# Normalised rows turned by transposing loads instead of by TensorE, and four PSUM banks for a first layer

## The edit

The rows that `stage_ffn` normalises are stored as rows of a new tensor `xn1_h` [4096 x 1024], straight from `xnb`, which now has four buffers. The loads of a chunk become transposing DMA loads from it. TensorE's transposes, the tensors `pt`, `xs` and `ident`, and VectorE's copies go. The two PSUM banks that `pt` had go to `ph`, which has four. The sum for the second layer's scale is now made in `ph[2]` and `ph[3]`, after the gelus of the first two chunks. At the seam, the store of the last tile is issued ahead of the loads of the residual, VectorE waits for the store of tile 30 ahead of its first decision, and ScalarE for the stores of tiles 28 and 29 ahead of the first activations.

```diff
-    xnb = at("xnb", 2 * D, BF16, 196 * K)
-    xs = at("xs", 2 * D, BF16, 200 * K)
+    xnb = at("xnb", 4 * D, BF16, 196 * K)
-    ph = [es_ps.enter_context(nc.psum_tensor("ff_ph%d" % b, [128, 512], F32)) for b in range(2)]
-    pt = [es_ps.enter_context(nc.psum_tensor("ff_pt%d" % b, [128, 512], F32)) for b in range(2)]
+    ph = [es_ps.enter_context(nc.psum_tensor("ff_ph%d" % b, [128, 512], F32)) for b in range(4)]
...
         def load_xn1(q):
-            for b in range(2):
-                sync.wait_ge(st_n[b], 16 * 2 * (q + 1))
-            sync.dma_start(out=fg_xn[:, (1 - q) * 4096:(2 - q) * 4096].rearrange("p (k t) -> p k t", k=NKT),
-                           in_=xn1_out[:, :, q * 512:(q + 1) * 512]).then_inc(fg_ldxn[q], 16)
+            for b in range(4):
+                sync.wait_ge(st_n[b], 16 * (q + 1))
+            sync.dma_start_transpose(out=fg_xn[:, (1 - q) * 4096:(2 - q) * 4096].rearrange("p (k t) -> p k t", k=NKT),
+                                     in_=xn1_dram[q * 512:(q + 1) * 512, :]).then_inc(fg_ldxn[q], 16)
...
                 j = i - 2
-                sync.wait_ge(dve_t, j + 1)
-                sync.dma_start(out=xn1_out[:, :, j * 128:(j + 1) * 128],
-                               in_=xs[:, (j % 2) * D:(j % 2 + 1) * D].rearrange("p (k t) -> p k t", k=NKT)).then_inc(st_n[j % 2], 16)
+                sync.wait_ge(dve_n, j + 1)
+                sync.dma_start(out=xn1_dram[j * 128:(j + 1) * 128, :],
+                               in_=xnb[:, (j % 4) * D:(j % 4 + 1) * D]).then_inc(st_n[j % 4], 16)
...
-        def turn(i):
...
-            for k in range(NKT):
-                ins = tensor.transpose(dst[:, k * 128:(k + 1) * 128],
-                                       xnb[:, (i % 2) * D + k * 128:(i % 2) * D + (k + 1) * 128], ident[:])
-            ins.then_inc(pe_t, 1)
...
-                if r >= 2:
-                    tensor.wait_ge(act_h, r - 1)
+                if r >= 4:
+                    tensor.wait_ge(act_h, r - 3)
+                if r == 2 * NTT:
+                    tensor.wait_ge(dve_a2, 1)
...
+                elif r == 2:
+                    tensor.wait_ge(att["act_mr"], NCH)
+                    tensor.wait_ge(att["dve_inv"], NCH)
...
-                    if s == 0 and n == 0 and q >= 2:
-                        turn(i - 1)
...
-                if s or q == 1:
-                    turn(i - 1)
...
-        def keep(i):
-            vector.wait_ge(pe_t, i + 1)
-            if i >= 2:
-                vector.wait_ge(st_n[i % 2], 16 * (i // 2))
-            vector.tensor_copy(out=xs[:, (i % 2) * D:(i % 2 + 1) * D], in_=pt[i % 2].bitcast(BF16)[:]).then_inc(dve_t, 1)
...
     def load_xn(sync, q):
         b = q % 2
-        sync.dma_start(
+        sync.dma_start_transpose(
             out=xn[:, (1 - b) * NKT * 512:(2 - b) * NKT * 512].rearrange("p (k t) -> p k t", k=NKT),
-            in_=xn_src[:, :, q * 512:(q + 1) * 512]).then_inc(ld_xn[b], 16)
+            in_=xn1_dram[q * 512:(q + 1) * 512, :]).then_inc(ld_xn[b], 16)
...
+        last = NTT - 1
+        sync.wait_ge(ff["dve_n"], NTT)
+        sync.dma_start(out=xn1_dram[last * 128:(last + 1) * 128, :], in_=ff["xnb"][:, 3 * D:4 * D]).then_inc(ff["st_n"][3], 16)
...
-                else:
-                    scalar.wait_ge(ff["pe_t"], NTT)
+                elif j % 2 == 0:
+                    scalar.wait_ge(ff["st_n"][j // 2], 16 * NCH)
...
-        vector.wait_ge(ff["pe_t"], NTT)
-        vector.wait_ge(ff["st_n"][1], 16 * (NTT // 2 - 1))
-        vector.tensor_copy(out=ff["xs"][:, D:2 * D], in_=ff["pt1"].bitcast(BF16)[:]).then_inc(ff["dve_t"], 1)
-        vector.wait_ge(ff["st_n"][0], 16 * NTT // 2)
+        vector.wait_ge(ff["st_n"][2], 16 * NCH)
```

More of the change, by code:

```diff
@@ L994, in stage_ffn @@
     a2 = at("a2", D, F32, 192 * K)
-    xnb = at("xnb", 2 * D, BF16, 196 * K)
-    xs = at("xs", 2 * D, BF16, 200 * K)
+    xnb = at("xnb", 4 * D, BF16, 196 * K)
     ones = at("ones", 128, F32, 204 * K)
     b1 = at("b1", NTT, F32, 207 * K + 384)
-    ident = at("ident", 128, BF16, 207 * K + 512)
     st = at("st", 2 * 16, F32, 204 * K + 1024)
@@ L1026, in stage_ffn @@
     st_x = [sem("st_x%d" % b) for b in range(4)]
-    st_n = [sem("st_n%d" % b) for b in range(2)]
-    pe_a, pe_h, pe_o, pe_t = sem("pe_a"), sem("pe_h"), sem("pe_o"), sem("pe_t")
+    st_n = [sem("st_n%d" % b) for b in range(4)]
+    pe_a, pe_h, pe_o = sem("pe_a"), sem("pe_h"), sem("pe_o")
     act_s, act_h = sem("act_s"), sem("act_h")
@@ L1031, in stage_ffn @@
     dve_o, dve_x, dve_b, dve_g = sem("dve_o"), sem("dve_x"), sem("dve_b"), sem("dve_g")
-    dve_p, dve_i, dve_n, dve_t, act_q = sem("dve_p"), sem("dve_i"), sem("dve_n"), sem("dve_t"), sem("act_q")
+    dve_p, dve_i, dve_n, act_q = sem("dve_p"), sem("dve_i"), sem("dve_n"), sem("act_q")
     xn_src = xn_dram.rearrange("p (k t) -> p k t", k=NKT)
-    xn1_out = xn1_dram.rearrange("p (k t) -> p k t", k=NKT)
     def sync_prog(sync):
@@ L1048, in load_xn1 @@
         def load_xn1(q):
-            for b in range(2):
-                sync.wait_ge(st_n[b], 16 * 2 * (q + 1))
-            sync.dma_start(out=fg_xn[:, (1 - q) * 4096:(2 - q) * 4096].rearrange("p (k t) -> p k t", k=NKT),
-                           in_=xn1_out[:, :, q * 512:(q + 1) * 512]).then_inc(fg_ldxn[q], 16)
-        sync.dma_start(out=ident[:], in_=d["d_ident"]).then_inc(ld_c, 16)
+            for b in range(4):
+                sync.wait_ge(st_n[b], 16 * (q + 1))
+            sync.dma_start_transpose(out=fg_xn[:, (1 - q) * 4096:(2 - q) * 4096].rearrange("p (k t) -> p k t", k=NKT),
+                                     in_=xn1_dram[q * 512:(q + 1) * 512, :]).then_inc(fg_ldxn[q], 16)
         sync.dma_start(out=b1[:], in_=d["d_b1_col"]).then_inc(ld_c, 16)
@@ L1148, in pe_prog @@
     def pe_prog(tensor):
-        def turn(i):
-            tensor.wait_ge(dve_n, i + 1)
-            if i >= 2:
-                tensor.wait_ge(dve_t, i - 1)
-            else:
-                tensor.wait_ge(dve_a2, 1)
-            dst = pt[i % 2].bitcast(BF16)
-            for k in range(NKT):
-                ins = tensor.transpose(dst[:, k * 128:(k + 1) * 128],
-                                       xnb[:, (i % 2) * D + k * 128:(i % 2) * D + (k + 1) * 128], ident[:])
-            ins.then_inc(pe_t, 1)
         def layer1(q):
@@ L1172, in layer1 @@
                     tensor.wait_ge(att["dve_ct"], NCH - 1)
+                elif r == 2:
+                    tensor.wait_ge(att["act_mr"], NCH)
+                    tensor.wait_ge(att["dve_inv"], NCH)
                 for k in range(NKT):
                     o = c * 4096 + k * 512 + (j % 4) * 128
-                    ins = tensor.matmul(ph[r % 2][:], sw1[:, o:o + 128],
+                    ins = tensor.matmul(ph[r % 4][:], sw1[:, o:o + 128],
                                         xc[:, (1 - q % 2) * 4096 + k * 512:(1 - q % 2) * 4096 + (k + 1) * 512],
@@ L1202, in layer2 @@
                     tensor.wait_ge(dve_2, 8)
-                    tensor.wait_ge(att["act_mr"], NCH)
-                    tensor.wait_ge(att["dve_inv"], NCH)
+                    tensor.wait_ge(act_h, 2 * NTT)
                     for n in range(2):
-                        ins = tensor.matmul(pt[n][:], ones[:], sum2[:, n * 512:(n + 1) * 512], start=True, stop=True)
+                        ins = tensor.matmul(ph[2 + n][:], ones[:], sum2[:, n * 512:(n + 1) * 512], start=True, stop=True)
                     ins.then_inc(pe_a, 1)
-                if s or q == 1:
-                    turn(i - 1)
         layer1(0)
         layer1(1)
-        tensor.wait_ge(ld_c, 32)
         layer2(0)
@@ L1235, in gelu @@
                 scalar.wait_ge(pe_o, 4 * q)
-            scalar.activation(out=hC(q)[:, j * 512:(j + 1) * 512], in_=ph[r % 2][:], func=AF.Gelu,
+            scalar.activation(out=hC(q)[:, j * 512:(j + 1) * 512], in_=ph[r % 4][:], func=AF.Gelu,
                               scale=a1[:, j:j + 1], bias=b1[:, j:j + 1]).then_inc(act_h, 1)
@@ L1263, in act_prog @@
         scalar.activation(out=att["warm"][:], in_=att["epsc"][:, 0:1], func=AF.Gelu)
-        scalar.wait_ge(ld_c, 32)
+        scalar.wait_ge(ld_c, 16)
         scalar.wait_ge(att["dve_a1"], 1)
@@ L1308, in dve_prog @@
         for n in range(2):
-            ins = vector.tensor_scalar(out=a2[:, n * 512:(n + 1) * 512], in0=pt[n][:], scalar1=1.0 / T, scalar2=None, op0=ALU.mult)
+            ins = vector.tensor_scalar(out=a2[:, n * 512:(n + 1) * 512], in0=ph[2 + n][:], scalar1=1.0 / T, scalar2=None, op0=ALU.mult)
         ins.then_inc(dve_a2, 1)
-        def keep(i):
-            vector.wait_ge(pe_t, i + 1)
-            if i >= 2:
-                vector.wait_ge(st_n[i % 2], 16 * (i // 2))
-            vector.tensor_copy(out=xs[:, (i % 2) * D:(i % 2 + 1) * D], in_=pt[i % 2].bitcast(BF16)[:]).then_inc(dve_t, 1)
         def normalize(i):
@@ L1323, in normalize @@
             vector.wait_ge(dve_i, i + 1)
-            if i >= 2:
-                vector.wait_ge(pe_t, i - 1)
```

(29 more changed lines are left out.)

## The computation

```python
xn = layernorm(x)
f = xn @ W + b
x = x + softmax(f @ f.T + distance_bias) @ f \
      + gelu(xn @ binarize(w1).T + b1) @ binarize(w2).T + b2      # the two sign layers
xn = layernorm(x)
v = xn @ Wv.T
x = x + real(cumsum(v * rotors) * conj(rotors)) @ Wo.T \
      + (silu(xn @ W_in.T + b_in) * on_path(xn @ W_in.T + b_in)) @ W_out.T   # 8 trees of depth 7
```

## The kernel as it stood

| | value |
|---|---|
| time, three runs | 2589.54 us median (2527.55, 2589.54, 2904.21) |
| the profiled execution | 2521.82 us, span 2520.3 us on its slowest core |
| spans of the 8 cores | 2505.2 to 2520.3 us, granted TensorE clock 0.996 to 0.999 |
| busy: TensorE matmul, VectorE, ScalarE, GpSimd | 99%, 48%, 29%, 16% |
| the chain that ended last | TensorE 92%, DMA 4%, VectorE 1%, ScalarE 1%, issue 1% |
| of it, `DMA xn1C_h<-ff_xs` | 2% |

### Profiler output for the unedited kernel

How to read it: one execution, slowest core, us unless ns; L and a number is a source line. 1 busy time by engine, 2 the same in 40 slices (tenths; PEclk the granted TensorE clock), 3 DMA queues, 4 the chain that set the end, 5 groups by cost and what they waited for, 6 DMA issues and landing times.

```text
span 2520.3 us, 33917 instructions; the slowest of 8 cores (2505.2 to 2520.3 us)
## 1 busy us (share of the span) xinstructions
PE 2485.9 (99%) x12496; PEld 1171.0 (46%) x12496; DVE 1212.3 (48%) x1407; ACT 741.0 (29%) x1084; POOL 401.3 (16%) x495
## 2 busy tenths in 40 slices
PE   8999999999999999999999999999989999999998
PEld 5554444554444444444444444444434444444443
DVE  5656656334445347233422112130476875677562
ACT  2455456323332137105142221304121122112210
POOL 0111111123457500000001000000011211121000
PEclk9999999999999999999999999999999999999999
DMA  7788869766667575352419132322822111201210
GB/s 213 181 203 203 179 179 289 196 192 184 187 211 211 161 150 101 92 123 72 109 30 179 51 84 60 75 70 65 151 71 84 52 50 67 84 26 68 76 67 34
DMA packets 132129, 307.37 MB, mean 122 GB/s; under 512 B 41728, under 2 KB 70784, under 8 KB 122752
## 3 DMA queue, kind: packets, MB, share of 16 engines
q1 hardware_dynamic: 93376, 189.33, 23.8%
q0 software_dynamic: 36288, 111.68, 21.7%
q10 hardware_dynamic: 2304, 4.20, 0.6%
HBM read 235.97 MB, written 109.05 MB: 137 GB/s over the span
## 4 chain that ended last, share of the span: by engine, by line
PE 92%; DMA 4%; DVE 1%; issue 1%; ACT 1%; POOL 0%; DVEq 0%; SPq 0%; ACTq 0%; POOLq 0%
PE at_fe L551 18%; PE ff_po L1193 17%; PE ff_ph L1175 16%; PE fg_ps L1544 9%; PE at_fe L516 8%; PE fg_po L1562 4%; PE fg_pm L1562 4%; PE at_fe L502 4%; PE fg_ps L1520 3%; PE fg_pm L1569 2%; PE fg_po L1569 2%; DMA xn1C_h<-ff_xs 2%; PE fg_pm L1557 1%; DMA e_h<-at_est 1%; DMA at_xt<-x 1%
## 5 line engine op out<-in xcount | busy, mean ns | idle before, releaser
L1175 PE MATMUL ff_ph<-ff_xc,ff_sw 128*128 128x512 bf16 x2048 | 445.7, 380 | 9.1 <-ACT ff_hC L1236 9.1
L551 PE MATMUL at_fe<-at_fT,at_aT 128*128 128x512 bf16 x2048 | 451.1, 379 | 0.0
L1193 PE MATMUL ff_po<-ff_sw,ff_hC 128*128 128x512 fp8e4 x2048 | 447.2, 379 | 0.3 <-ACT ff_sw L1228 0.3
L1175 PEld LDWEIGHTS ff_ph<-ff_xc,ff_sw 128*128 128x128 fp8e4 x2048 | 199.9, 98 | 252.0 <-issue 14.2
L1193 PEld LDWEIGHTS ff_po<-ff_sw,ff_hC 128*128 128x128 bf16 x2048 | 199.4, 98 | 236.8 <-issue 1.4
L551 PEld LDWEIGHTS at_fe<-at_fT,at_aT 128*128 128x128 bf16 x2048 | 198.6, 98 | 232.5 <-issue 4.0
L1236 ACT ACTIVATE ff_hC<-ff_ph,ff_b,at_a 128x512 bf16<-128x512 f32 x256 | 198.3, 777 | 267.7 <-PE ff_ph L1175 267.5
L516 PE MATMUL at_fe<-at_fC 128*128 128x512 bf16 x1152 | 257.3, 379 | 1.9 <-ACT at_fC L663 1.0
L1544 PE MATMUL fg_ps<-fg_xn,fg_win 128*128 128x512 bf16 x1024 | 232.5, 382 | 0.0
L1629 ACT ACTIVATE fg_acts<-fg_ps,fg_binc 128x512 bf16<-128x512 f32 x128 | 86.9, 687 | 454.1 <-DVE fg_dec L1713 447.1
L516 PEld LDWEIGHTS at_fe<-at_fC 128*128 128x128 bf16 x1152 | 110.6, 98 | 127.3 <-issue 3.8
(11 more groups left out here) (149 smaller groups left out, 2521.5 us busy)
## 6 DMA issues: line engine op xcount, KB each, us to landing
at_ein<-e_h SPq DMA_DIRECT2D x64, 1024.0 KB, 7.8
e_h<-at_est POOLq DMA_DIRECT2D x72, 512.0 KB, 9.5
at_xt<-x SPq DMA_DIRECT2D x32, 512.0 KB, 7.4
x1p_h<-at_xr POOLq DMA_DIRECT2D x32, 512.0 KB, 6.2
ff_xo<-x1p_h SPq DMA_DIRECT2D x32, 512.0 KB, 5.2
ff_xo<-x POOLq DMA_DIRECT2D x32, 512.0 KB, 5.8
x_h<-ff_xo SPq DMA_DIRECT2D x32, 512.0 KB, 3.0
fg_xo<-x_h SPq DMA_DIRECT2D x32, 512.0 KB, 5.8
```

The source lines that it names most:

```text
L551: ins = tensor.matmul(pfe[i % 2][:, n * 512:(n + 1) * 512], aT[s % 2][:, t * 2048 + b * 512 + r * 128:t * 2048 + b * 512 + (r + 1) * 128], ...
L1175: ins = tensor.matmul(ph[r % 2][:], sw1[:, o:o + 128], xc[:, (1 - q % 2) * 4096 + k * 512:(1 - q % 2) * 4096 + (k + 1) * 512], start=(k == ...
L1193: ins = tensor.matmul(po[i % 2][:, n * 512:(n + 1) * 512], hC(q)[:, j * 512 + s * 128:j * 512 + (s + 1) * 128], sw2[:, j * 1024 + n * 512: ...
```

## On the chip

The edit saved 1.2% of the run time.

The kernel takes 2496.47 us (median of 4 runs, 2493.05 to 2500.91). The ratio to the kernel before is 0.9879, 95% interval 0.9852 to 0.9906; the comparison leaves disturbed executions out, which lift the plain median of before to 2558.55 us, while its undisturbed runs beside these took 2527.1 and 2527.6 us. So the change is worth 1.2%, some 31 us (24 to 37).

A forecast was written before the change was run, and what follows sets the result against it. TensorE was taken to bound the kernel; 14 us (turns) + 7 (banks) + 5 (seam) = 26 us off the profiled 2521.8 us gave 2496, put at 2500 us as some seam may stay, range 2478 to 2570.

The forecast's parts named there:

- The turns: Second sign layer: TensorE no longer turns 32 normalised tiles at 0.45 us each, 14.2 us saved.
- The two more banks: Sign layers: two more PSUM banks let TensorE run two matmul groups further ahead of the gelu evictions, about 7 us saved.
- six short waits: TensorE's short waits for gelu evictions, 3.8 us in all, claimed to go.
- one long wait: TensorE's longest wait for a gelu eviction, 5.3 us, claimed to shrink by about 3.5 us.
- The seam: Between the stages: TensorE stands 6.6 us while the tree's first decision awaits two stores; 4 to 6.6 us saved.
- The transposing loads: Eight added loads of 1 MB, issued about 86 us ahead of use; claimed hidden even if several times slower.
- The way to a slower end: Transposing loads of 100 us or more: last six cost some 14 us each, seam some 40 us; about 2620 us.

## Looking back

### Why the prediction was right, and where a term was mis-sized

The forecast was 2500 us, a gain of 1.0% in three terms, all of them time on TensorE; measured were 2496.47 us and a gain of 1.2% (ratio 0.9879, 0.9852 to 0.9906). The main cause is that TensorE, which is busy from the kernel's start to its end, lost work and waits: with two banks and TensorE's turns put back into the changed kernel (nobody reading their result) it took 0.9968 of the time before, with the two banks alone 0.9912, and as changed 0.9879. That ladder splits the gain into about 0.56% for the turns, 0.33% for the banks and 0.32% for the seam between the stages. The step of the banks is not clear by the times alone (0.9887 to 0.9936 against 0.9852 to 0.9906); the waits and spans of the cores, below, show it. That the forecast's sum of 2496 us meets the measured time within 1 us is partly luck: the gain was some 5 us larger than the 26 us of the sum, and the profiled execution that it was taken from was some 5 us below the 2527 us of the kernel before in the comparison.

- **The turns, forecast at 14 us: right.** A turn is eight transposes in 0.45 us, between matmuls that follow without a gap, so it costs TensorE its full time. Putting 31 of them back took the step from 0.9912 to 0.9968, 0.0056 of 2527 us or 14 us; 31 times 0.445 us is 13.8. On cores without another wait the two sign layers took 904.9 us before and 904.8 with two banks and the turns back. That kernel leaves VectorE's copies out, so these cost nothing there: they lay off the path, as forecast.

- **The two more banks, forecast at 7 us: about right in sum, but one half rested on a wait taken as fixed.** The forecast had six short waits of TensorE for ScalarE's gelus go, and one long wait early in the first chunk shrink by 3.5 us, the time of two groups of matmuls. The six waits of 0.63 us at the chunks' starts went, as said: there ScalarE loads its gelu table (1.28 us), and TensorE now has three more groups of 1.7 us to work on meanwhile instead of one. With two banks alone put back, they were there again on all cores, and the sign layers took at least 891.7 us against 886.2. The six cost more than their 3.8 us: with the turns' 13.8 us taken off, cores without a long wait come to some 891 us, 5 above 886.2; why, no run shows. The other half, that the one long wait would fall from 5.3 to about 1.8 us, rested on one core of one execution, and on the slowest core after the change it was 9.7 us. Its length is set by a load: ScalarE's program has the first sign of the second layer's weights after the ninth gelu, and until these weights land all later gelus stand behind it. TensorE gets 11 groups far with two banks and 13 with four. The load took 13.2 to 20.1 us over the cores of the profile before, 16.4 to 27.7 us after, and 13.3 to 23.4 us in the five kernels of the experiments; why it was 27.7 us once, no run shows. On every core that waited, the wait is this time less some 14.5 us before (20.1 us of load and 5.5 of wait, 15.8 and 1.3) and less 18.0 after (19.2 and 1.2, 21.7 and 3.7, 27.7 and 9.7). So the banks do give the 3.5 us of the forecast wherever the load takes longer than 18 us, but how long it takes they don't touch. With the signs moved eight gelus back, no core waited, at loads of up to 23.4 us, and the kernel took 0.9853 (0.9836 to 0.9869).

- **The seam, forecast at 4 to 6.6 us: under-sized.** Between the stages TensorE stood 6.6 us for the trees' first decision, which waited for stores of rows; the forecast took most or all of that off. The last stage went from 655.1 to 658.8 us to 648.5 to 648.7 on all cores, 8.1 us in the median. The forecast took the wait of 6.6 us as the whole price. But after it TensorE ran slowly for a while, as the chain of the profile before shows on its slowest core:

```profile
1839.93 1.01 PE fg_pm L1557 x2
1840.95 5.73 PE fg_ps L1544 x16
1846.68 0.43 PE fg_pm L1557 x2
1847.11 3.45 PE fg_ps L1544 x16
```

The 16 matmuls behind the wait took 5.73 us and the next 16 took 3.45, which adds 2.3 us (the granted clock was 0.59 from 1839.9 to 1846.6 us and 1.00 from there to 1860), and the two in front of them took 1.01 us instead of 0.43. These rows were there to be read. The skipped last turn, 0.45 us, lies in this stretch too. On that core the four parts make 9.9 us (6.6, 2.3, 0.6 and 0.45), of the 10.1 by which its 658.8 us lie above 648.7.

- **What shortened the seam: of three reasons that were given, the length of the runs counted.** The forecast named an earlier issue, the loss of a second copy, and runs of 2 KB instead of 256 B. With 256 B runs put back and all else as changed, the store that the decision waits for (tile 30, the last but one) took 25 us, the wait was 7.1 to 10.6 us on the eight cores, and the kernel took 0.9912 (0.9890 to 0.9933). So the other two reasons without the longer runs gained nothing. Whether the longer runs would have been enough without the earlier issue, no run shows: on the slowest core after the change the store landed about 1 us before VectorE began the decision (issued at 1805.0 us, 10.5 us at most to landing, begun at 1816.7). With runs of 2 KB no store of these rows took more than 11.8 us on the slowest core, and VectorE began its first decision without waiting. The Trainium skill, DMA: Bandwidth & Descriptors, section "Why small descriptors are slow (HBM only)", puts a fixed cost on every packet and every descriptor. Beside the weights' load the direction agrees (24.7 us in the median against 10.4); with no weights in flight no such cost shows here: stores in 256 B runs landed after 3.7 us and those in 2 KB runs after 4.0. How the two transfers hold each other up, no run shows.

- **The transposing loads, forecast as hidden: right.** They landed after 9.8 us in the median, against 8.6 for the plain ones before, and are issued some 86 us ahead of use. With plain loads of the same rows in their place, which landed after 10.0, the kernel took 0.9865 (0.9842 to 0.9888), and the last stage the same 648.7 us in the median. The way to a slower end, loads of 100 us or more, did not come. The Trainium skill, Advanced Engine Details and Errata, section "X-Bar Transpose (TRN2)", says that these transfers are as fast as regular ones: the landing times agree to about 1 us, and no run here shows the rate of a longer transfer.

### What to carry to other kernels

Where one engine runs from end to end, an operation moved from it to a DMA that is issued far enough ahead gains its full time, and a trace says beforehand how much: the time of one times their number. A wait of that engine costs more than its length when the work behind it runs slowly, so read the rows after the wait too, and read it on all cores before taking its length from one: a wait that a load sets varies with that load. Where a small store is awaited while large loads are in flight, store it in long runs; with no large load beside it, the length of its runs made no difference here.

### What the runs showed of the hardware that was not expected

TensorE's granted clock falls in a long wait and stays low for a while behind it. The windows around the 9.7 us wait of the changed kernel on core 6 (us, then busy time of each engine, granted clock, DMA share, GB/s):

```profile
924.00:934.20 10.20, 0.55 (x3) 0.05 (x1) 1.77 (x1) 1.78 (x3) 0.00 (x0) 0.71 1.07 160
934.30:938.60 4.30, 4.30 (x11) 1.51 (x12) 4.30 (x1) 4.30 (x6) 0.00 (x0) 0.51 1.05 168
938.60:950.00 11.40, 11.35 (x54) 5.12 (x54) 11.09 (x4) 8.58 (x11) 0.75 (x1) 1.00 0.79 122
```

For 4.3 us after the wait the clock is 0.51, so at the lower of its two levels, 1.2 of 2.4 GHz, and then 1.00. The sign layers of this core took 898.6 us against 886.2 on cores without a wait: 12.4 us for a wait of 9.7. On two other cores of the same execution a wait of 3.7 us cost 6.9 (893.1 us) and one of 1.2 us cost 1.4 (887.6). The Trainium skill, TensorE: Matmul & The Clock Gate, Part 1, gives these two levels for an idle and a busy engine, and these rows agree.

The issue of a transposing load of 1 MB keeps SyncE for 7.2 us in the median of the last six, that of a plain one for 0.38 to 0.53 us. Here SyncE has the time: with plain loads the last stage was no shorter. What it costs where an awaited store stands behind such an issue, no run here shows.
